# The order of the routed stage: layer by layer over both batches instead of batch by batch

## The chip, the cores and the metric

One core of a Trainium2 chip runs the kernel. The metric is the device time of one execution in microseconds (us), as the median of several runs. TensorE (PE) does the matmuls, VectorE (DVE), ScalarE (ACT) and GpSimd (POOL) the elementwise work, SyncE (SP) starts the transfers.

## The reference, cut to what matters

Two batches of 1,152 tokens of width 64 go through six steps: a token mixer joined with a text embedding (1,024 + 128 tokens), a masked attention, the routed network that the change touches, an attention of 8 heads with sigmoid weights, and a mixture of 8 experts. Each of the last four works on a normalized copy of h and adds its result to h. The routed network (HID is 128, 2 layers, 16 experts, tokens routed in 64 groups of 36):

```python
h = relu(flat @ Wi.T + bi)
for l in range(n_layers):
    shared = (einsum('nd,shd->snh', h, Ws[l]) + bs[l][:, None, :]).mean(axis=0)
    routed = zeros_like(h)
    for e in range(n_experts):
        ye = h @ Wr[l, e].T + br[l, e]
        routed = routed + where((route == e)[:, None], ye, 0.0)
    h = relu(shared + routed + h)
out = h @ Wo.T + bo
```

Layer 1 of a token needs only layer 0 of the same token; the two batches are independent here.

## The kernel before, in words

Each engine has its own list of instructions, written out in the order in which it runs; semaphores tie the lists together. Stages are named by letters: c is the masked attention, d the routed network, e the attention of 8 heads, f the mixture. Tokens stand in 18 tiles of 128 (9 per batch).

The routed stage works in chunks of 8 groups, 288 tokens (DG, DW). There are 8 chunks (NDC), 4 per batch (DBC), and each is done once per layer, so DSTEP lists 16 pairs (layer, chunk). Before, the order is: batch 0 layer 0, batch 0 layer 1, batch 1 layer 0, batch 1 layer 1. For each entry n of DSTEP:

- TensorE runs d_chunk(n) (L669 to L694): 2 matmuls with the shared weights over 288 tokens (L688), one for each half of the output, and 16 with the weights of the groups' experts (L692). Each matmul of 32-bit data is two instructions in the profile, so a chunk shows as 4 and 32. Layer 0 waits for the input's ReLU of its batch (d_h0), layer 1 for the ReLU of the same chunk (d_h1). The result lies in one of four banks of PSUM, n % 4.
- VectorE runs d_sum(n) (L1114): result plus bias of the groups, to SBUF.
- ScalarE runs a ReLU into the next layer's tile (L1384).

Between the chunks other work is put in at fixed places:

- Batch 1's normalization (norm_step "d", steps 0 to 6) runs on VectorE after the first d_sums, as D_NORM says: steps 0 and 1 are sum and centring (L380, L383), 2 squares (L387), 3 the sum of squares and the variance (L390, L392), 4 scales by the power that GpSimd computes (L322, then L399 for this stage or L395 for stage e), 5 and 6 split the result into two parts (L403, L406).
- D_TR_AT says after which chunks TensorE transposes batch 1 (L446, groups 3, 4, 5 of four, four and one tiles; the first of them waits for d_split, and group 5 uses the bank of group 3 again). ScalarE copies each group (L459).
- D_IN_AT says after which chunk d_input(1) multiplies batch 1 by the first weights (L368, L369; three products of 384 tokens, each followed by a ReLU on ScalarE, L1377; the third waits for the ReLU of the first).
- D_OUT_AT says after which chunk d_output(0) (L703) computes the stage's output of batch 0, and VectorE adds it to h (d_add(0), L1124).
- E_NORM_AT says after which d_sum the first normalization of stage e, for batch 0, starts: one step after each d_sum (steps 5 and 6 are empty for it).

After the last chunk come d_output(1) and d_output(2) for tiles 9 to 14 and 15 to 17, their adds (d_add(1), d_add(2)), each followed by the first normalization steps of its tiles, and then TensorE's transposes for stage e. These wait for batch 0's normalized tiles (e_xn) and for all three adds (h3 of 3); SyncE's loads of the mixture's weights (L292, L293) wait for the same three adds. Expert weights come in two parts, 40 groups and then 24; chunk 5 of layer 0 is the first to need the second part (L676).

Of the kernel before, what the change touches and what calls it, by code (L numbers as in the profile page):

```python
# [28 lines left out]
B = 2  # L29
# [10 lines left out]
LAYERS, EXPERTS = 2, 16  # L40
# [50 lines left out]
def program(nc, x_stack, w_stack, w_plain, w_factors, w_late, gamma_t, w_br, w_poly, ids, turns, route, w_route, out):  # L91
    with ExitStack() as ctx:
# [5 lines left out]
        def s(name):  # L98
            if name not in sems:
                sems[name] = ctx.enter_context(nc.semaphore(name))  # L100
            return sems[name]
# [116 lines left out]
        NORM_FIRST, NORM_STEPS = 4, 7  # L218
# [4 lines left out]
        NDC = GROUPS // DG  # L223
        DBC = NDC // B

        DSTEP = [(l, c) for b in range(B) for l in range(LAYERS) for c in range(b * DBC, (b + 1) * DBC)]
        NDS = len(DSTEP)
        D_NORM = ((0, 1), (2, 3), (), (4, 5), (6,))
        D_TR_AT, D_IN_AT = {5: (3, 4), 6: (5,)}, 6
        D_OUT_AT, E_NORM_AT = NDS // B, NDS // B + 1  # L230
        D_IN_BANK = (3, 4, 5, 6, 7, 6)
        D_OUTS = ((0, 9, 6), (9, 6, 5), (15, 3, 4))

# [67 lines left out]
        def tiles_of(st, n):  # L301
            t0, k = NORM_PARTS[st][n]
            return slice(t0, t0 + k)

        def nth(st, n):

            return sum(len(parts) for name, parts in NORM_PARTS.items() if name < st) + n + 1
# [65 lines left out]
        def norm_step(dve, st, b, i):  # L373


            t = tiles_of(st, b)
            n_t = t.stop - t.start
            n = nth(st, b)
            if i == 0:
                dve.reduce_sum(stat[:, 0, t], h[:, t, :], AX_X).then_inc(s("norm_sum"), 1)  # L380
            if i == 1:
                dve.wait_ge(s("norm_sum"), n)
                dve.scalar_tensor_tensor(out=xc[:, t, :], in0=stat[:, 0, t].unsqueeze(2).broadcast_to([P, n_t, D]),  # L383
                                         scalar=-1.0 / D, in1=h[:, t, :], op0=ALU.mult, op1=ALU.add).then_inc(s("norm_xc"), 1)
            if i == 2 and st != "c":
                dve.wait_ge(s("norm_xc"), n)
                dve.tensor_tensor(sq[:, t, :], xc[:, t, :], xc[:, t, :], ALU.mult).then_inc(s("norm_sq"), 1)  # L387
            if i == 3:
                dve.wait_ge(s("norm_sq"), n)
                dve.reduce_sum(stat[:, 1, t], sq[:, t, :], AX_X).then_inc(s("norm_ssq"), 1)  # L390
                dve.wait_ge(s("norm_ssq"), n)
                dve.tensor_scalar(stat[:, 1, t], stat[:, 1, t], 1.0 / D, EPS, ALU.mult, ALU.add).then_inc(s(st + "_var"), 1)  # L392
            if i == 4 and st in "ef":
                dve.wait_ge(s(st + "_rstd"), b + 1)
                dve.tensor_tensor(x2[:, t, :, :], xc[:, t, :].unsqueeze(2).broadcast_to([P, n_t, 2, D]),  # L395
                                  stat[:, 2, t].unsqueeze(2).unsqueeze(3).broadcast_to([P, n_t, 2, D]), ALU.mult).then_inc(s(st + "_xn"), 1)
            if i == 4 and st in "cd":
                dve.wait_ge(s(st + "_rstd"), b + 1)
                dve.tensor_tensor(xc[:, t, :], xc[:, t, :], stat[:, 2, t].unsqueeze(2).broadcast_to([P, n_t, D]),  # L399
                                  ALU.mult).then_inc(s("norm_xn"), 1)  # L400
            if i == 5 and st == "d":
                dve.wait_ge(s("norm_xn"), n)
                dve.tensor_copy(split[:, t, 0:D], xc[:, t, :]).then_inc(s("norm_xhi"), 1)  # L403
            if i == 6 and st in "cd":
                dve.wait_ge(s("norm_xhi"), n)
                dve.tensor_tensor(split[:, t, D:P], xc[:, t, :], split[:, t, 0:D].bitcast(F32),  # L406
                                  ALU.subtract).then_inc(s(st + "_split"), 1)
# [71 lines left out]
        def _(pe):  # L479
# [189 lines left out]
            def d_chunk(n):  # L669

                l, c = DSTEP[n]
                if n == 0:
# [95 lines left out]
            def pv(n):  # L770

                u, j = n // J, n % J
                b, _, pair = unit_of(u)
                t, first, last = b * J + j, n % WIN == 0, n % WIN == WIN - 1
                pe.wait_ge(s("e_sig"), n + 1)
                if u == 0:
                    values_read(t)
                if u == NCH * PAIRS:
                    pe.wait_ge(s("e_v_late"), j + 1)
                if first and n >= 2 * WIN:  # L780
                    pe.wait_ge(s("f_yb"), KT * (n // WIN - 1))
                for hd in range(2):
                    for r in range(2):
                        o = acc_banks(n // WIN)[r] * BANK
                        v = v_all[r * D:(r + 1) * D, t, (2 * pair + hd) * D:(2 * pair + hd + 1) * D]
                        m = pe.matmul(ps[hd * D:(hd + 1) * D, o:o + CH], v, pe_ring[r * D:(r + 1) * D, n % RING, hd, :],  # L786
                                      start=first, stop=last, skip_group_check=True)
                m.then_inc(s("e_pv"), 1)
# [156 lines left out]
        def _(dve):  # L945
# [164 lines left out]
            def d_sum(n):  # L1110

                l, c = DSTEP[n]
                dve.wait_ge(s("d_f"), n + 1)
                dve.tensor_tensor(res[:, c * DW:(c + 1) * DW].rearrange("p (g t) -> p g t", t=GT),  # L1114
                                  bank(n % 4, 0, DW).rearrange("p (g t) -> p g t", t=GT),
                                  bias_g[:, l, c * DG:(c + 1) * DG].unsqueeze(2).broadcast_to([P, DG, GT]),
                                  ALU.add).then_inc(s("d_z"), 1)

            def d_add(n):
                t0, k, bk = D_OUTS[n]  # L1120
                t, o = slice(t0, t0 + k), bk * BANK
                dve.wait_ge(s("d_hb"), 1 if n == 0 else 2)
                dve.wait_ge(s("d_o"), n + 1)
                dve.tensor_tensor(h[:, t, :], ps[:, o:o + k * D].rearrange("p (j d) -> p j d", d=D), h[:, t, :],  # L1124
                                  ALU.add).then_inc(s("h3"), 1)

            for n in range(NDS):
                d_sum(n)
                if n == 0:
                    dve.wait_ge(s("h2"), 2)  # L1130
                for i in D_NORM[n] if n < len(D_NORM) else ():
                    norm_step(dve, "d", 1, i)
                if n == D_OUT_AT:
                    d_add(0)
                    dve.wait_ge(s("h3"), 1)
                if 0 <= n - E_NORM_AT < NORM_STEPS:
                    norm_step(dve, "e", 0, n - E_NORM_AT)
            d_add(1)
            dve.wait_ge(s("h3"), 2)
            norm_first(dve, "e", 1)  # L1140
# [181 lines left out]
        def _(act):  # L1322
# [51 lines left out]
            def d_input(b):  # L1374
                for n in range(b * NCH, (b + 1) * NCH):
                    act.wait_ge(s("d_in"), n + 1)
                    act.activation(hid[0][:, n * CH:(n + 1) * CH], bank(D_IN_BANK[n], 0, CH), ACT.Relu, bias=plain[:, C_BI:C_BI + 1])\  # L1377
                       .then_inc(s("d_h0"), 1)

            d_input(0)  # L1380
            for n, (l, c) in enumerate(DSTEP):
                cols = slice(c * DW, (c + 1) * DW)
# [129 lines left out]
```

## Time and profile before

| | us |
|---|---|
| median of 3 runs | 533.56 (533.07 to 533.97) |
| the profiled execution | 531.03 |
| its span | 529.0 |
| TensorE busy in it | 477.3 (90%) |
| VectorE busy | 216.7 (41%) |
| ScalarE busy | 245.3 (46%) |
| GpSimd busy | 53.1 (10%) |
| mean granted clock of TensorE | 0.934 |

The profile is of one execution. Its times are counted from the start of the span. A busy share is a mean over six stages, so it doesn't say what a moved step costs; the order of time and the waits around the routed stage do. The granted clock is a share of 2.4 GHz: 1.00 is 2.4, 0.50 is 1.2.

### The profile page before, as it was taken

The page shows a single profiled execution, that of the slowest core. Times are in us where ns is not written, and L with a number is a line of the kernel's source. Part 1 is how long each engine was busy: PE and PEld are TensorE (multiplying, and loading weights), DVE is VectorE, ACT ScalarE, POOL GpSimd, SP SyncE. Part 2 cuts the span into 40 slices and gives each one's busy share as a digit, 9 for nine tenths or more (in the row PEclk, how much of TensorE's full clock was granted, in tenths as well). Part 3 has the DMA queues.
Part 4 walks back from the last instruction along what each step waited for, and adds up shares of the span by engine and source line. Part 5 has one row for each costly group of instructions (what it writes and reads, how often), then busy time and mean ns, then how long its engine had stood idle before and what let it go on. Part 6 is the DMA issues. An engine that isn't in the chain of part 4 may idle for free.

```text
span 529.0 us, 13411 instructions
## 1 busy us (share of the span) xinstructions
PE 477.3 (90%) x5790; PEld 273.0 (52%) x5790; DVE 216.7 (41%) x449; ACT 245.3 (46%) x358; POOL 53.1 (10%) x49
## 2 busy tenths in 40 slices
PE   5999477997789699999999999999999999999952
PEld 3645465653667455556455545544454455545532
DVE  6684643675606641112306230623062306230546
ACT  4000152443232355556575557555755575557510
POOL 1000110011201100000300030003000300030021
PEclk9899678997969799999999999999999999999965
DMA  8943333100000100000000000000000000000000
GB/s 304 307 121 100 105 94 100 40 1 1 2 1 2 44 1 2 1 2 2 1 1 10 2 2 2 10 1 2 1 10 2 1 2 11 1 1 2 9 1 7
DMA packets 14647, 17.42 MB, mean 33 GB/s; under 512 B 4016, under 2 KB 12608, under 8 KB 14528
## 3 DMA queue, kind: packets, MB, share of 16 engines
q1 hardware_dynamic: 14528, 16.59, 10.5%
q8 instruction: 45, 0.74, 0.6%
q14 instruction: 10, 0.08, 0.1%
q0 software_dynamic: 64, 0.00, 0.0%
HBM read 16.00 MB, written 0.59 MB: 31 GB/s over the span
## 4 chain that ended last, share of the span: by engine, by line
PE 76%; DVE 9%; issue 9%; POOL 2%; ACT 1%; DMA 1%; POOLq 1%; SPq 0%; DVEq 0%; ACTq 0%
PE ps L767 24%; PE ps L786 23%; PE ps L528 3%; PE ps L361 2%; PE ps L605 2%; PE ps L362 2%; PE ps L446 2%; PE ps L739 2%; PE ps L692 2%; POOL stat L322 2%; PE ps L730 1%; PE ps L638 1%; PE ps L688 1%; PE ps L832 1%; DMA plain<-w_plain 1%
## 5 line engine op out<-in xcount | busy, mean ns | idle before, releaser
L1405 ACT ACTIVATE big<-ps 128x768 f32<-128x768 f32 x216 | 175.0, 810 | 125.3 <-PE ps L767 124.1
L767 PE MATMUL ps<-big,x_t 64*64 64x384 f32 x1728 | 179.6, 485 | 0.3 <-DVE mid L1159 0.3
L786 PE MATMUL ps<-big,mid 64*64 64x384 f32 x1728 | 178.4, 482 | 0.0
L786 PEld LDWEIGHTS ps<-big,mid 64*64 64x64 f32 x1728 | 67.4, 133 | 71.9 <-issue 66.1
L767 PEld LDWEIGHTS ps<-big,x_t 64*64 64x64 f32 x1728 | 63.9, 133 | 53.4 <-issue 48.0
L322 POOL TENSOR_TENSOR stat<-stat 128x3 f32<-128x3 f32 (+2 forms) x13 | 16.3, 1255 | 418.8 <-DVE stat L392 418.8
L1153 DVE COPY big<-ps 128x384 f32<-128x384 f32 x24 | 13.4, 558 | 93.3 <-PE ps L730 93.3
L355 POOL TENSOR_TENSOR big<-small,big 128x24 f32<-128x24 f32 x6 | 25.0, 4165 | 33.4 <-DVE big L1212 33.4
L1367 ACT ACTIVATE mid<-ps,small 128x1152 f32<-128x1152 f32 (+7 forms) x18 | 16.0, 888 | 26.2 <-DVE small L1097 26.2
L446 PE MATMUL ps<-plain,halves 128*128 128x128 f32 x36 | 8.8, 416 | 15.5 <-DVE halves L406 15.1
L692 PEld LDWEIGHTS ps<-mid,big 128*64 128x64 f32 x512 | 20.0, 151 | 3.7 <-issue 1.5
L1097 DVE TENSOR_REDUCE small<-ps 128x1 f32<-128x1152 f32 (+7 forms) x18 | 16.8, 939 | 12.1 <-PE ps L644 12.0
L1266 DVE TENSOR_REDUCE raw<-big 128x64 f32<-128x576 f32 x18 | 21.1, 1172 | 0.6
L1418 ACT ACTIVATE big<-ps,plain 128x384 f32<-128x384 f32 x24 | 13.7, 578 | 14.9 <-PE ps L819 14.9
L605 PE MATMUL ps<-mid 128*64 128x512 f32 (+3 forms) x72 | 17.9, 567 | 2.8 <-DVE mid L1085 1.8
L692 PE MATMUL ps<-mid,big 128*64 128x36 f32 x512 | 19.2, 235 | 0.0
L1250 DVE TENSOR_TENSOR big<-ps,big 128x512 f32<-128x512 f32 x18 | 12.4, 690 | 15.8 <-PE ps L832 15.8
L1384 ACT ACTIVATE mid<-mid 128x288 f32<-128x288 f32 x16 | 7.0, 443 | 25.5 <-DVE mid L1114 25.5
L1159 DVE COPY mid<-ps 128x512 f32<-128x512 f32 x13 | 9.0, 690 | 21.7 <-PE ps L739 21.7
L1171 DVE SCALAR_TENSOR_TENSOR big<-ps,small,big 128x384 f32<-128x384 f32 x6 | 3.7, 618 | 32.7 <-ACT big L1412 32.7
L1331 ACT COPY big<-ps 20x256 f32<-20x256 f32 x1 | 0.4, 361 | 34.8 <-PE ps L522 34.8
L638 PE MATMUL ps<-halves 128*128 128x512 f32 (+3 forms) x34 | 13.8, 405 | 2.9 <-ACT mid L1367 2.3
(168 smaller groups left out, 523.7 us busy)
## 6 DMA issues: line engine op xcount, KB each, us to landing
big<-w_route SPq DMA_DIRECT2D x64, 128.0 KB, 2.1
mid<-gamma_t SPq DMA_DIRECT2D x8, 512.0 KB, 8.6
raw<-x_stack SPq DMA_DIRECT2D x4, 256.0 KB, 3.8
big<-w_factors SPq DMA_DIRECT2D x1, 832.0 KB, 15.6
out<-raw SPq DMA_DIRECT2D x6, 96.0 KB, 1.8
plain<-w_plain SPq DMA_DIRECT2D x1, 521.5 KB, 5.3
big<-w_stack SPq DMA_DIRECT2D x1, 292.0 KB, 2.6
big<-w_late SPq DMA_DIRECT2D x1, 256.0 KB, 3.0
```

The lines of the kernel that those rows point to most:

```text
L322: pool.tensor_tensor(stat[:, 2, t], stat[:, 1, t], stat[:, 3, t], ALU.pow).then_inc(s(st + "_rstd"), 1)
L355: pool.tensor_tensor(gate[1][:, t, :], base_e.unsqueeze(2).broadcast_to([P, KT, ME]), gate[0][:, t, :], ALU.pow).then_inc(s("f_exp"), 1)
L446: m = pe.transpose(bank(tr_bank(st, n), i * P, (i + 1) * P), tile, ident)
L605: m = pe.matmul(ps[r * D:(r + 1) * D, 6 * BANK:6 * BANK + k * P], vs[n % 3], pc_tiles[n % 3][:, r, 0:k, :], start=(j == 0), stop=(j == J - ...
L638: pe.matmul(ps[:, o + c0:o + c1], x_hl[:, (b * J + j) * P:(b * J + j + 1) * P], gc_hi[b][:, c0:c1], start=True, stop=False, skip_group_che ...
L692: m = pe.matmul(ps[k * D:(k + 1) * D, d0 + g * GT:d0 + (g + 1) * GT], wr[:, c * DG + g, l, k * D:(k + 1) * D], hid[l][:, o + g * GT:o + (g ...
L767: m = pe.matmul(ps[k * D:(k + 1) * D, o:o + CH], x, g_ring[u % GR][hd * D:(hd + 1) * D, :], start=True, stop=True)
L786: m = pe.matmul(ps[hd * D:(hd + 1) * D, o:o + CH], v, pe_ring[r * D:(r + 1) * D, n % RING, hd, :], start=first, stop=last, skip_group_chec ...
L1097: dve.reduce_max(small[:, n % 2:n % 2 + 1], ps[:, o:o + w], AX_X, negate=True).then_inc(s("c_max"), 1)
L1266: dve.reduce_sum(h[:, n, :], parts[i].rearrange("p e d -> p d e"), AX_X).then_inc(s("h5"), 1)
L1367: act.activation(pc[n % 3][:, 0:w], ps[:, o:o + w], ACT.Exp, bias=small[:, n % 2:n % 2 + 1], accum_out=small[:, 2 + n % 2:3 + n % 2]).then ...
L1405: act.activation(pe_ring[:, n % RING, :, :], ps[:, o:o + 2 * BANK].rearrange("p (h t) -> p h t", h=2)[:, :, 0:CH], ACT.Tanh, scale=0.5 * f ...
```

## The change

DSTEP now runs layer 0 for all 8 chunks and then layer 1 for all 8. The places of the other work follow: batch 1's normalization has its steps after the first four d_sums, all its transposes and d_input(1) stand after the fourth chunk, d_output(0) stands after entry 12 and not 8, and stage e's first normalization starts after entry 13 and not 9. Only three of its steps (0, 1, 2) then fit beside chunks, and a new loop runs the others behind the last d_sum, ahead of d_add(1).

```diff
-        DSTEP = [(l, c) for b in range(B) for l in range(LAYERS) for c in range(b * DBC, (b + 1) * DBC)]
+        DSTEP = [(l, c) for l in range(LAYERS) for c in range(NDC)]
         NDS = len(DSTEP)
-        D_NORM = ((0, 1), (2, 3), (), (4, 5), (6,))
-        D_TR_AT, D_IN_AT = {5: (3, 4), 6: (5,)}, 6
-        D_OUT_AT, E_NORM_AT = NDS // B, NDS // B + 1
+        D_NORM = ((0, 1), (2, 3), (4, 5), (6,))
+        D_TR_AT, D_IN_AT = {3: (3, 4, 5)}, 3
+        D_OUT_AT, E_NORM_AT = NDS - DBC, NDS - DBC + 1
@@
                 if 0 <= n - E_NORM_AT < NORM_STEPS:
                     norm_step(dve, "e", 0, n - E_NORM_AT)
+            for i in range(NDS - E_NORM_AT, NORM_STEPS):
+                norm_step(dve, "e", 0, i)
             d_add(1)
```

## Rows read from the trace of the kernel before

**Rows 1.** The page, part 4, shares of the chain by engine.
```profile
PE 76%; DVE 9%; issue 9%; POOL 2%; ACT 1%; DMA 1%; POOLq 1%; SPq 0%; DVEq 0%; ACTq 0%
```

**Rows 2.** TensorE in order of time: start, us, line, form, count [idle before <-releaser].
```profile
125.62 2.15 PE L446 MATMUL ps<-plain,halves 128*128 128x128 f32 x9 [1.97 <-DVE halves L406]
...
134.14 0.71 PE L688 MATMUL ps<-mid,plain 128*64 128x288 f32 x4 [0.44 <-ACT mid L1377]
...
135.55 0.71 PE L688 MATMUL ps<-mid,plain 128*64 128x288 f32 x4
...
141.74 1.11 PE L692 MATMUL ps<-mid,big 128*64 128x36 f32 x32
145.47 1.97 PE L446 MATMUL ps<-plain,halves 128*128 128x128 f32 x8 [2.62 <-DVE halves L406]
...
150.86 0.44 PE L368 MATMUL ps<-halves,w_hi 128*128 128x384 f32 x1 [0.93 <-ACT halves L459]
...
153.15 1.23 PE L688 MATMUL ps<-mid,plain 128*64 128x288 f32 x4
...
155.84 1.21 PE L688 MATMUL ps<-mid,plain 128*64 128x288 f32 x4
```

**Rows 3.** The chain of waits, in order of time: start, us, what ran.
```profile
138.07 0.67 DVE tmp L387
...
139.80 1.82 POOL stat L322
...
141.64 1.96 DVE tmp L399
...
144.75 0.68 DVE halves L406
```

**Rows 4.** ScalarE in order of time, the copies and the last ReLU of batch 1's input.
```profile
147.47 0.59 ACT L459 CAST halves<-ps 128x512 fp32r<-128x512 f32 x1 [0.27 <-PE ps L446]
...
150.56 0.25 ACT L459 CAST halves<-ps 128x128 fp32r<-128x128 f32 x1
...
153.26 0.58 ACT L1377 ACTIVATE mid<-ps,plain 128x384 f32<-128x384 f32 x1 [0.69 <-PE ps L369]
```

**Rows 5.** TensorE in order of time, the stage's end.
```profile
168.83 1.07 PE L692 MATMUL ps<-mid,big 128*64 128x36 f32 x32
171.20 1.27 PE L703 MATMUL ps<-plain,mid 128*64 128x64 f32 x36 [1.29 <-ACT mid L1384]
175.78 1.82 PE L446 MATMUL ps<-plain,xs 128*128 128x128 f32 x9 [3.31 <-DVE raw L1124]
```

**Rows 6.** VectorE and GpSimd in order of time, the stage's end.
```profile
167.10 1.81 POOL L322 TENSOR_TENSOR stat<-stat 128x9 f32<-128x9 f32 x1 [24.13 <-DVE stat L392]
...
168.95 1.36 DVE L395 TENSOR_TENSOR xs<-tmp,stat 128x1152 f32<-128x1152 f32 x1 [1.37 <-POOL stat L322]
170.22 0.82 DVE L1114 TENSOR_TENSOR mid<-ps,raw 128x288 f32<-128x288 f32 x2
172.24 0.56 DVE L1124 TENSOR_TENSOR raw<-ps,raw 128x384 f32<-128x384 f32 x1 [1.20 <-PE ps L703]
```

**Rows 7.** Windows: stretch, us, busy (instructions) by engine, granted clock, DMA share, GB/s.
```profile
69.50:73.70 4.20, 3.72 (x16) 3.24 (x17) 0.92 (x3) 1.70 (x4) 0.00 (x0) 0.50 0.32 94
73.70:77.00 3.30, 3.30 (x25) 2.95 (x24) 1.49 (x3) 2.22 (x6) 0.00 (x0) 0.99 0.31 84
...
125.00:131.80 6.80, 6.17 (x20) 3.08 (x20) 0.90 (x3) 2.14 (x5) 0.00 (x0) 0.50 0.00 1
...
145.50:148.90 3.40, 3.40 (x24) 2.58 (x26) 0.28 (x1) 1.61 (x3) 0.00 (x0) 0.51 0.00 0
...
152.30:159.10 6.80, 6.80 (x86) 5.39 (x88) 0.80 (x2) 1.29 (x3) 0.00 (x0) 0.50 0.01 2
...
176.20:182.90 6.70, 5.98 (x55) 4.20 (x57) 3.69 (x8) 3.99 (x7) 1.42 (x2) 0.50 0.27 86
```

**Rows 8.** SyncE's issues in order of time.
```profile
94.52 0.34 SPq L286 DMA_DIRECT2D big<-w_route  x1
```

## The prediction

> **What bounds the kernel now.** I read the page's chain of waits first: TensorE holds 76% of it and VectorE 9% [rows 1]. So a step counts if TensorE waits for it. The routed stage (I call its 16 work items chunks 0 to 15, by their place in DSTEP) runs from 134.1 us to the first transposes of the next stage at 175.8. In TensorE's order of time the reader is to see one chunk per 1.41 us, from 134.14 to 135.55 [rows 2]; then, behind chunk 5 (its last piece ends at 141.74 + 1.11 = 142.85), an idle 2.62 us until VectorE's L406 lets the transposes of batch 1 start at 145.47. After those come chunk 6, the last transpose, d_input(1) from 150.86, and chunk 7 from 153.15. The end of chunk 15 is at 168.83 + 1.07 = 169.90 [rows 5], the outputs follow at 171.20, and then TensorE is idle 3.31 us for VectorE's third add (L1124) before the transposes of the next stage at 175.78. The windows show that the granted clock is 0.50 after such waits (1.2 GHz instead of 2.4): from 125.0 to 131.8, from 145.5 to 148.9, from 152.3 to 159.1, and from 176.2 to 182.9 [rows 7].
>
> **The middle: what batch 1 no longer has beside it.** VectorE's normalization of batch 1 starts as before behind d_sum(0), and it is a chain. Step 2 starts at 138.07, the power on GpSimd at 139.80, step 4 at 141.64, step 6 at 144.75 and ends at 145.43 [rows 3]. The new D_NORM moves steps 4 and 5 from after d_sum(3) to after d_sum(2), and step 6 from after d_sum(4) to after d_sum(3). Before, d_sum(3) ran while VectorE waited for GpSimd, and d_sum(4) ran between steps 5 and 6. Now d_sum(3) takes the place of d_sum(4) and nothing else changes, so the release of the transposes stays at 145.4. The cover is what goes: only chunks 0 to 3 stand ahead of it, done at 134.14 + 4 x 1.415 = 139.80, so TensorE is idle for 5.67 us instead of 2.62. The wait for d_split holds everything queued behind it on TensorE, which is the transposes, d_input(1) and all twelve other chunks, and with them ScalarE's copies.
>
> Then three groups of transposes run, with nothing between them. Group 4 was copied by ScalarE from 147.47 on, 0.59 us long [rows 4]; group 5 reuses the bank of group 3, so it needs that group's copy, which is before 147.47, and its own copy of 0.25 us comes behind group 4's: all copied at 147.47 + 0.59 + 0.25 = 148.31. From there to work: before it was 150.81 (150.56 + 0.25) to the end of the last ReLU at 153.26 + 0.58 = 153.84 [rows 4], 3.03 us. Chunk 4 is now of batch 1, so unlike chunk 7 of before it waits for that last ReLU; TensorE starts 0.14 us behind it. That gives 151.5, and 151.9 if all of it runs at the low clock. I take 151.7.
>
> From 151.7 on there are 12 chunks at 1.415 (17.0) and d_output(0), 36 small matmuls; 36 such took 1.27 us [rows 5], with the drain of the last, for which I take off 0.2: 1.1. That is 18.1 us at the high clock. A chunk at the low clock takes 155.84 - 153.15 = 2.69 us [rows 2], so each microsecond of low clock costs 0.47. How long is it low? After work came back, the clock rose 3.4 us later (145.47 to 148.9) and 6.2 us later (125.62 to 131.8, rows 2 and 7), and the stretch around the ReLU wait lasted 6.8 us (152.3 to 159.1) [rows 7]. The bounds are 0 (it rose before chunk 4 and stays) and 6.8 us; I take 4.9, near the middle of the observed rises, which costs 2.3 us. Chunk 15 plus d_output(0) then end at 151.7 + 18.1 + 2.3 = 172.1, against 169.9: the middle costs 2.2 us (bounds -0.1 and 3.1).
>
> A rule to weigh here: the stretch 69.5 to 73.7, at 0.50, held 16 matmul rows that were only transposes, and behind it the clock was 0.99 [rows 7]. The Trainium skill (TensorE: Matmul & The Clock Gate, section Part 4: PE-mode transpose) says that transposes don't count as TensorE activity in the way matmuls do. By that rule the transposes from 145.5 can't bring the clock back, and low time among the chunks is at least 3.4 us; by the trace they can, and the bound of 0 stays. The difference is 1.6 us; the row contradicts the rule, yet my 4.9 would stand with either.
>
> The layer boundary itself is worth nothing on either side: chunk 4 of before (layer 1 after four chunks) started without a wait, and the new distance of eight is only longer. Late expert weights are now wanted at chunk 5 and not 9; SyncE issued the last load of them at 94.52 [rows 8], 59 us ahead, so this costs 0; if they were late, chunk 5 would wait.
>
> **The end: a normalization without cover.** Before, batch 0 of the next stage's normalization ran beside chunks 9 to 15: its power at 167.10 and its last step at 168.95, all under TensorE's work [rows 6]. Now batch 0's output comes at chunk 12, and steps 0, 1, 2 follow d_sum 13, 14, 15. So behind chunk 15's end (X) VectorE has, in series: d_sum(15) 0.48; step 2 to the power's start 1.73 (138.07 to 139.80 in rows 3, the same shapes); power 1.84; step 4, L395, 1.36 [rows 6]. Sum 5.41. Only then d_add(1), and from d_add(1) to the transposes 175.78 - 172.24 = 3.54 us of unchanged adds and first steps [rows 5, 6]. New: X + 8.95. Before: 175.78 - 169.90 = X + 5.88. The end costs 3.1 us. The outputs' matmuls (X + 1.3 to X + 2.3) lie under it. Every step is VectorE's or GpSimd's, in queue order, so what is queued behind step 4 (d_add(1), d_add(2), the first steps of tiles 9 to 17) all shift, and for d_add(2) wait TensorE's transposes and SyncE's two loads. Below 3.1 it goes only if the power or L395 is shorter than its row; L395 could grow as L399 did (1.96 for half the elements, beside GpSimd's add; rows 3), but GpSimd has nothing beside it here. Bounds 2.9 and 3.7.
>
> In the next stage TensorE starts colder (idle about 6.7 us, not 3.3). It was already at 0.50 from 176.2 to 182.9 [rows 7]. With rises 3.4 to 6.2 us after steady work begins (2.5 us behind the first transpose) the low stretch lasts 5.9 to 8.7 us against 6.9: -0.5 to +0.8, I take +0.2. After that nothing differs.
>
> **Sum.** 2.2 + 3.1 + 0.2 = 5.5 us. The profiled execution took 531.03 us (span 529.0); that gives 536.5. The median of the runs is 533.56, 2.5 us above it; on that footing I predict 539.1. Bounds added: low -0.1 + 2.9 - 0.5 = 2.3, high 3.1 + 3.7 + 0.8 = 7.6, that is 535.9 to 541.2.
>
> **Rivals.** (a) Only the middle counts: the end's normalization is absorbed by waits that VectorE has anyway (1.20 us before d_add(1), rows 6). Then about +2.4: 536.0. Against it: VectorE's idle there is short beside 5.41 us. (b) The clock is low for longer: 12.4 us among the chunks, twice the longest rise seen, instead of 4.9 (7.5 x 0.47 = 3.5), and 2 us longer in the next stage (0.9). Then 5.5 + 4.4 = +9.9: 543.5. For it: two longer idles; against: the twelve chunks are unbroken. (c) The other side, faster: the place is TensorE's clock. If the unbroken twelve chunks all run at 2.4 GHz (2.3 us less than my sum) and the clock doesn't fall across the end's wait, the 6.9 low microseconds of before cost nothing (6.9 x 0.47 = 3.2 less, and my 0.2 goes): 5.5 - 2.3 - 3.2 - 0.2 = -0.2, that is 533.4. It decides where both hold, and it is faster by more than can be missed only if chunk 4 also starts 1 us earlier: 532.4. Against it: 2.6 and 3.3 us of idle already brought 0.50, and both idles double. (d) The order hardly matters because TensorE's waits in both kernels are for a chain on VectorE that doesn't move: 533.6. True for the middle's release, but the work behind it is longer by four chunks.
>
> **Chances.** Forecast 0.77, (a) 0.08, (b) 0.08, (c) 0.03, (d) 0.04. Range 536.4 to 541.6: it holds the forecast's bounds but for the corner where every term is at its least, and leaves (a), (b), (c) and (d) out in part. About 0.2% (1.1 us) is what can be told from no change: faster 0.03, same 0.04, slower 0.93.
>
> **What would show it.** TensorE idle about 5.7 us before the transposes near 145.5; chunk 4 starting at 151.5 to 151.9 behind L1377; no wait at the layer boundary or at chunk 5; L322 and L395 of batch 0 behind chunk 15; TensorE idle some 6.7 us before the next stage's first transposes at about 181; the next stage from there of the old length. It is wrong if the transposes are released earlier than 145, if chunk 15 ends before 170.5, or if the first transposes of the next stage come before 179.

## The result and the profile after

| | before | changed |
|---|---|---|
| median, 20 runs each | 530.26 us | 537.76 us |
| the profiled execution | 531.03 us | 537.51 us |
| its span | 529.0 us | 535.3 us |
| mean granted clock | 0.934 | 0.934 |

The ratio of the changed kernel to the one before is 1.0103, with a 95% interval of 1.0073 to 1.0133: slower by 5.5 us (3.9 to 7.1) on 530.26. Two executions of before (542 us) and four of the changed kernel (545 to 546 us) ran disturbed, at a lower mean clock; they are in the medians and not in the ratio. By the ratio the changed kernel takes 530.26 x 1.0103 = 535.7 us, just below the range of the prediction (536.4 to 541.6), although the difference is the one forecast (5.5 us). The base had moved: the three runs known to the prediction had a median of 533.56, the twenty have 530.26.

TensorE in order of time, in the changed kernel (start, us, line, form, count, idle before it and what ended it), as in [rows 2, 5]:

```profile
136.20 0.71 PE L688 MATMUL ps<-mid,plain 128*64 128x288 f32 x4 [0.44 <-ACT mid L1379]
...
140.96 1.11 PE L692 MATMUL ps<-mid,big 128*64 128x36 f32 x32
147.52 2.27 PE L446 MATMUL ps<-plain,halves 128*128 128x128 f32 x9 [5.45 <-DVE halves L406]
150.33 0.69 PE L368 MATMUL ps<-halves,w_hi 128*128 128x384 f32 x1 [0.54 <-ACT halves L459]
...
153.75 1.23 PE L688 MATMUL ps<-mid,plain 128*64 128x288 f32 x4 [0.67 <-ACT mid L1379]
...
156.44 1.18 PE L688 MATMUL ps<-mid,plain 128*64 128x288 f32 x4
...
158.36 0.68 PE L688 MATMUL ps<-mid,plain 128*64 128x288 f32 x4
...
172.69 1.07 PE L692 MATMUL ps<-mid,big 128*64 128x36 f32 x32
...
182.66 2.15 PE L446 MATMUL ps<-plain,xs 128*128 128x128 f32 x9 [7.29 <-DVE raw L1124]
```

Four chunks, 5.45 us of idle time, the transposes and the input, then chunk 4 right behind the last ReLU (0.67 us), the other chunks, and 7.29 us of idle time before stage e's transposes. The idle time of 2.62 us in [rows 2] and that of 3.31 us in [rows 5] are these two. The chain of waits (start, us, what ran) at the end of the stage shows what fills the second:

```profile
174.27 0.68 DVE tmp L387
174.95 0.02 issue
174.97 0.77 DVE stat L390
175.74 0.02 issue
175.76 0.18 DVE stat L392
175.95 0.07 issue
176.01 1.82 POOL stat L322
177.83 0.02 issue
177.86 0.04 DVE xs L395
177.89 1.24 issue
179.13 0.56 DVE raw L1124
```

Batch 0's steps 2, 3 and the power are now on the chain, and L395 with them (from its start to that of the next instruction it takes 1.27 us, which this view splits into 0.04 and 1.24 of "issue"); in [rows 6] the power and L395 lay beside chunks. The windows (stretch, us, busy time and count by engine PE, PEld, DVE, ACT, POOL, then granted clock, DMA share, GB/s) give the clock:

```profile
17.60:24.40 6.80, 6.02 (x18) 4.92 (x18) 3.85 (x4) 0.00 (x0) 0.00 (x0) 0.50 1.05 233
55.20:75.60 20.40, 11.43 (x51) 10.44 (x51) 12.13 (x22) 5.12 (x9) 4.96 (x4) 0.50 0.33 98
...
147.40:157.50 10.10, 8.64 (x59) 6.17 (x59) 0.52 (x2) 3.40 (x7) 0.00 (x0) 0.50 0.01 2
177.90:188.10 10.20, 4.72 (x37) 3.70 (x41) 7.62 (x15) 3.41 (x6) 2.17 (x2) 0.50 0.18 57
```

The last two are the stretches at 1.2 GHz in the stage and behind it. The first two lie ahead of it, in code that the change doesn't touch, and are longer than in the first profile of before. So I cut every profile at four instructions that all kernels have (the start of the first chunk, the end of the last, the first transposes of stage e, and those of its batch 1) and subtract the rows' times:

| us | first chunk starts | it to the last chunk's end | on to e's transposes | on to those of batch 1 | rest of the span |
|---|---|---|---|---|---|
| before | 134.14 | 35.76 | 5.88 | 14.25 | 338.97 |
| changed | 136.20 | 37.56 | 8.90 | 13.71 | 338.93 |
| difference | 2.06 | 1.80 | 3.02 | -0.54 | -0.04 |

The spans differ by 6.3 us. The change made 4.28 of them; 2.06 came before the first instruction that it touches. Those were two executions; the interval of the ratio holds 4.28 as well as 5.5. So that the ratio gives just the 5.5 us of the forecast is in part luck: the stretches sum to 1.2 us less.

### The profile page after: what moved, and what is told of

It is laid out like the page before. It is cut to its first block, busy times and chain, and to the rows that moved or that the text cites. A ratio compares the mean times of both kernels' runs of the same rounds, so it can differ in the third digit from the quotient of the medians.

```text
span 535.3 us, 13410 instructions
## 1 busy us (share of the span) xinstructions
PE 478.6 (89%) x5790; PEld 274.9 (51%) x5790; DVE 217.1 (41%) x449; ACT 245.6 (46%) x358; POOL 53.3 (10%) x49
## 4 chain that ended last, share of the span: by engine, by line
PE 76%; DVE 9%; issue 9%; POOL 2%; ACT 1%; POOLq 1%; DMA 1%; SPq 0%; DVEq 0%; ACTq 0%
PE ps L767 24%; PE ps L786 23%; PE ps L528 3%; PE ps L361 3%; PE ps L605 2%; PE ps L692 2%; PE ps L362 2%; PE ps L446 2%; PE ps L739 2%; POOL stat L322 2%; PE ps L688 1%; PE ps L730 1%; PE ps L638 1%; PE ps L832 1%; PE ps L819 1%
## 5 line engine op out<-in xcount | busy, mean ns | idle before, releaser
L692 PEld LDWEIGHTS ps<-mid,big 128*64 128x64 f32 x512 | 18.8, 144 | 3.6 <-issue 1.0
L692 PE MATMUL ps<-mid,big 128*64 128x36 f32 x512 | 18.1, 229 | 0.0
L368 PE MATMUL ps<-halves,w_hi 128*128 128x384 f32 (+1 forms) x20 | 10.5, 524 | 6.8 <-DVE halves L957 5.3
```

What stands on the lines that cost most here:

```text
L692: m = pe.matmul(ps[k * D:(k + 1) * D, d0 + g * GT:d0 + (g + 1) * GT], wr[:, c * DG + g, l, k * D:(k + 1) * D], hid[l][:, o + g * GT:o + (g ...
```

## The experiments

All ratios are to the kernel before, run beside each on the same chip. The first three columns are stretches of the profile, cut as in the table above. In e2, e11 and e12 the first chunk starts late (at 141.98, 144.04 and 142.34 us). What follows the last cut is as long as in the others, so their stretches can be read beside them.

| | middle | end | to batch 1 of e | sum | ratio (95%) |
|---|---|---|---|---|---|
| before | 35.76 | 5.88 | 14.25 | 55.89 | 1 |
| changed | 37.56 | 8.90 | 13.71 | 60.17 | 1.0103 (1.0073 to 1.0133) |
| e1_end_only | 35.69 | 8.91 | 14.57 | 59.17 | 1.0078 (1.0043 to 1.0114) |
| e2_middle_only | 37.67 | 6.40 | 14.82 | 58.89 | 1.0068 (1.0038 to 1.0098) |
| e3_power_covered | 37.65 | 6.87 | 14.65 | 59.17 | 1.0074 (1.0038 to 1.0110) |
| e4_cover_back | 37.69 | 8.89 | 15.21 | 61.79 | 1.0096 (1.0067 to 1.0125) |
| e5_late_wait | 35.62 | 2.48 | 16.21 | 54.31 | 1.0025 (0.9987 to 1.0064) |
| e6_batch0_ahead | 29.29 | 5.87 | 14.29 | 49.45 | 0.9914 (0.9865 to 0.9964) |
| e7_ahead_late | 29.29 | 2.49 | 17.10 | 48.88 | 0.9879 (0.9837 to 0.9920) |
| e8_fill_middle | 39.07 | 8.89 | 14.01 | 61.97 | 1.0162 (1.0114 to 1.0210) |
| e9_fill_both | 39.09 | 15.37 | 12.49 | 66.95 | 1.0236 (1.0194 to 1.0277) |
| e10_before_filled | 32.72 | 8.59 | 12.50 | 53.81 | 0.9966 (0.9922 to 1.0010) |
| e11_ahead_filled | 29.30 | 8.60 | 12.50 | 50.40 | 0.9894 (0.9858 to 0.9930) |
| e12_fill_both_short | 34.25 | 8.89 | 12.53 | 55.67 | 1.0068 (1.0030 to 1.0107) |
| e13_before_fill_short | 34.17 | 5.88 | 12.53 | 52.58 | 0.9924 (0.9879 to 0.9969) |
| e14_ahead_fill_short | 29.29 | 5.86 | 12.53 | 47.68 | 0.9914 (0.9877 to 0.9950) |

For three kernels the sum of the columns and the ratio disagree by more than the interval: e5_late_wait (1.6 us less than before by the columns, 0.7 less to 3.4 more by the ratio), e12_fill_both_short (0.2 less, against 1.6 to 5.7 more) and e14_ahead_fill_short (8.2 less, against 2.7 to 6.5 less). The rest of the span is the same in all profiles, so the gap lies ahead of the first chunk, or in executions whose stretch was another than in the one profiled; which, no run shows. The account of the causes below rests on the stretches. The ratios tell only larger differences.

### The two places apart

**e1_end_only**: the kernel before, with

```diff
-        D_OUT_AT, E_NORM_AT = NDS // B, NDS // B + 1
+        D_OUT_AT, E_NORM_AT = NDS - DBC, NDS - DBC + 1
...
+            for i in range(NDS - E_NORM_AT, NORM_STEPS):
+                norm_step(dve, "e", 0, i)
             d_add(1)
```

> Chunks run batch by batch and batch 1's normalization, transposes and input stay as before; only batch 0's output, its add and the first normalization of stage e move behind the chunk at place 12, with the steps left over run behind the last one. Theory 1 (two places lose their cover, and the costs add): from the end of the last chunk to the first transposes of stage e 8.9 us instead of 5.9, the kernel 3.0 us slower than before, the middle of the stage as before (transposes of batch 1 after 2.6 us of idle time). Rival 1 (the lower clock of TensorE makes the whole difference, the lost cover none): the end costs under 1 us. Rival 2 (the two costs are not separate): the kernel is as slow as the changed one, 4.8 us above before.

Measured: the end takes 8.91 us, the middle is that of before, the ratio is 1.0078 (4.1 us; 2.3 to 6.0). The end's price is 3.03 us and stands alone. So rival 1 falls, and by the stretches rival 2 too: 3.3 us in sum against the changed kernel's 4.28. The interval of the ratio alone would still hold rival 2's 4.8.

**e2_middle_only**: the changed kernel, with

```diff
-        D_OUT_AT, E_NORM_AT = NDS - DBC, NDS - DBC + 1
+        D_OUT_AT, E_NORM_AT = NDS - DBC, NDS // B + 1
```

> The changed kernel, but the first normalization of stage e, for batch 0, starts after the entry at place 9 as before. It then reads h before batch 0's routed output is added, so this output is left out of what stage e normalizes; instructions and their number are the same. Theory 1: the middle alone is left: TensorE waits 5.5 us for the transposes of batch 1, the end of the stage is 5.9 us as before, and the kernel is 1.8 us slower than before. Rival 1 (clock alone): the kernel is slower by all of 4.8 us if the low clock in the middle is the cause. Rival 2 (the waits for the late add of batch 0's output cost something of their own): the end stays above 7 us.

Measured: middle 37.67 (1.91 more than before), end 6.40, ratio 1.0068 (3.6 us; 2.0 to 5.2). The middle's price is as in the changed kernel. The end has 0.5 us more than before, because VectorE's step 4 now delays the last d_sums; the outputs wait 1.82 us and not 1.29. The value of 1.8 us that was expected for the whole is just below the interval, and the 3.0 us that the columns sum to lie inside it.

**e3_power_covered**: the changed kernel, with

```diff
-            for i in range(NDS - E_NORM_AT, NORM_STEPS):
+            for i in range(NDS - E_NORM_AT, NORM_FIRST):
                 norm_step(dve, "e", 0, i)
...
             norm_first(dve, "e", 1)
+            norm_second(dve, "e", 0)
             d_add(2)
```

> The changed kernel, but step 4 of batch 0's normalization (the one that waits for GpSimd's power) runs behind the add and first steps of tiles 9 to 14, which fill the wait. Theory 1 (the end is one chain on VectorE and GpSimd): the 1.9 us in which VectorE waits for the power are gone, the end of the stage takes 7.0 us and not 8.9, the kernel is 1.9 us faster than the changed one, 2.9 us slower than before. Rival 1 (clock): the end's chain is not what TensorE pays for; no difference from the changed kernel. Rival 2 (the add waits for TensorE's second output anyway): the gain is under 1 us.

Measured: the end is 6.87 us, 2.03 less than in the changed kernel. So the end is one chain on VectorE and GpSimd, and the wait for the power is a part of it that other adds can fill. Of the gain 0.94 us was given back in the next column, where the clock stayed low for longer. The ratio is 1.0074 (3.9 us more than before, where 2.9 were expected), and its interval overlaps with that of the changed kernel; only the stretch shows the gain clearly.

### Cover or clock in the middle

**e4_cover_back**: the changed kernel, with

```diff
-        DSTEP = [(l, c) for l in range(LAYERS) for c in range(NDC)]
+        DSTEP = [(0, 0), (0, 1), (0, 2), (0, 3), (1, 0), (1, 1), (1, 2), (0, 4), (0, 5), (0, 6), (0, 7), (1, 3), (1, 4), (1, 5), (1, 6), (1, 7)]
-        D_TR_AT, D_IN_AT = {3: (3, 4, 5)}, 3
+        D_TR_AT, D_IN_AT = {5: (3, 4), 6: (5,)}, 6
```

> The changed kernel with three chunks of layer 1 of batch 0 put back ahead of batch 1's layer 0, and batch 1's transposes and input at their old places (5 and 6). The end of the stage stays as in the changed kernel, and so does the chunk behind the input's last ReLU, which is one of batch 1. Theory 1: TensorE waits 2.6 us and not 5.5 for the transposes; the wait for the ReLU stays; the middle costs under 1 us, and the kernel is about 1 us faster than the changed one. Rival 1 (the wait for the ReLU is what costs in the middle): no difference from the changed kernel.

Measured: the wait for the transposes is 2.62 us again, and the middle is 37.69, no shorter than 37.56. The theory that the cover alone counts missed here. The windows of this kernel:

```profile
142.80:146.10 3.30, 3.21 (x20) 2.40 (x20) 0.76 (x3) 1.98 (x4) 0.00 (x0) 0.50 0.00 0
146.10:149.50 3.40, 2.17 (x35) 1.60 (x33) 0.46 (x1) 1.22 (x4) 0.00 (x0) 1.00 0.00 0
149.50:159.70 10.20, 9.42 (x112) 7.33 (x114) 1.09 (x3) 1.90 (x4) 0.00 (x0) 0.50 0.01 2
159.70:169.20 9.50, 9.50 (x256) 8.28 (x254) 4.65 (x9) 2.66 (x6) 0.00 (x0) 1.00 0.02 3
```

The clock rose at 146.1, in the middle of the transposes and copies, where there was little to speed up, and fell again at 149.5 for 10.2 us, through three chunks. In the changed kernel it was low through waits and only 3.75 us of chunks (153.75 to 157.5). What the three covering chunks saved, the clock took for the most part. Rival 1, the wait for the ReLU, had the number right (no difference). The wait itself is 0.67 us, a third of the 1.93 by which this middle is longer than that of before. The same wait of 0.67 us stands in e6_batch0_ahead and e12_fill_both_short below, with the clock at 1.00 behind it, so alone it doesn't bring the clock down; whether it kept it down for longer here, no run shows.

**e6_batch0_ahead**: the kernel before, with

```diff
-        D_TR_AT, D_IN_AT = {5: (3, 4), 6: (5,)}, 6
+        D_TR_AT, D_IN_AT = {7: (3, 4, 5)}, 7
```

> The opposite of the change in the middle: the order of chunks as before, but all eight chunks of batch 0 run ahead of batch 1's transposes and input (place 7 for both), so that VectorE's chain has the longest cover. Theory 1 (cover counts): the chunks end at 145.5, when the chain ends, so TensorE has no wait for the transposes (2.6 us less), but the copies and ReLUs of batch 1 stand open (about 2.5 us); with a clock that stays high the eight chunks of batch 1 start about 5 us earlier than before; 2 to 5 us faster. Rival 1 (clock alone, and it falls anyway): under 1 us either way.

Measured: middle 29.29, 6.5 us less than before; ratio 0.9914 (4.6 us; 1.9 to 7.2). The windows of this kernel:

```profile
132.80:144.20 11.40, 11.40 (x288) 10.26 (x288) 8.82 (x15) 2.19 (x5) 3.18 (x2) 1.00 0.01 3
144.20:149.40 5.20, 2.99 (x18) 1.94 (x15) 0.92 (x3) 3.97 (x9) 0.00 (x0) 1.00 0.00 0
149.40:162.00 12.60, 12.55 (x324) 10.89 (x324) 7.25 (x13) 2.66 (x6) 1.81 (x1) 1.00 0.02 4
```

Eight chunks (288 instructions) end as VectorE's chain ends. TensorE is busy for 2.99 of the 5.2 us of copies and ReLUs that now stand open, and the clock is 1.00 throughout. The first chunk of batch 1 starts 16.70 us behind the first chunk of all instead of 21.70, the 5 us that were expected; the other 1.5 are the low clock that before still had until 159.1.

**e8_fill_middle**, **e9_fill_both** and **e10_before_filled** put matmuls of no use ahead of the waits, so that TensorE is busy in them:

```diff
+            def fill(count, bk):
+                for _ in range(count):
+                    pe.matmul(bank(bk), plain[:, K_WS:K_WS + HID], plain[:, 0:BANK], start=True, stop=True)
...
+                if n == min(D_TR_AT):
+                    fill(12, 4)
                 if n in D_TR_AT:
                     pe.wait_ge(s("d_split"), 2)
...
             d_output(2)
+            fill(16, 2)
```

The first has only the fill in the middle (12), the second both (12, 16), the third is the kernel before with 5 and 7.

> The changed kernel with 12 matmuls of no use (128 x 128 by 512 columns, about 0.44 us each at the high clock, into a free bank) ahead of TensorE's wait for batch 1's transposes: they fill the 5.45 us and delay nothing. Theory 2 (what a wait in the middle costs is the wait itself plus the low clock it brings; the clock's part is the larger): the wait is as long as before in time, but the clock stays at 1.00 through transposes and chunks, the middle (first chunk to the end of the last) takes 37.6 - 4.8 = 32.8 us, the kernel is 4 to 5 us faster than the changed one, about as fast as the kernel before. Theory 1 (the lost cover alone counts): under 1 us gained.

> As e8_fill_middle, with 16 such matmuls also ahead of the wait before stage e's first transposes (7.3 us). Theory 2: the clock stays at 1.00 there too, and the way from the first transposes to those of batch 1 is shorter than 13.7 to 14.3 us by the low time that it held, at most 2 to 3 us, less where the values wait for their copies and not for TensorE; 1 to 3 us faster than e8. Rival: that way is bound by VectorE's and ScalarE's copies; no difference from e8.

> The kernel before with the same kind of matmuls in its two waits, 5 in that of 2.62 us and 7 in that of 3.31 us. Theory 2: the low clock after both waits goes (10.2 us in the middle, 6.8 in the next stage), and the kernel is 4 to 7 us faster than before; the changed kernel filled in the same way (e9_fill_both) stays slower than this one by what the lost cover itself costs, 3 us at the end and 2 to 3 in the middle. Theory 1: under 1 us gained.

Measured: all three ran over their waits, as this row of e8_fill_middle shows (TensorE in order of time):

```profile
140.85 10.57 PE L709 MATMUL ps<-plain 128*128 128x512 f32 x24
```

Two instructions make one matmul, so one took 0.88 us and not 0.44. The transposes of batch 1 start 16.20 us behind the first chunk instead of 11.32. Of these 4.88 us, 3.37 come back: from the transposes to the last chunk's end it takes 22.87 us instead of 26.24. That is the price of the low clock in the middle of the changed kernel. In e10_before_filled, which ran over by 1.70, the same way takes 19.69 instead of 24.43: 4.74 us in the kernel before. Where the wait ahead of stage e is filled too, the way from e's transposes to those of batch 1 is 12.50 (e10_before_filled) instead of 14.25 and 12.49 (e9_fill_both) instead of 13.71. The expectations for the totals missed in all three (e8_fill_middle was to be faster than the changed kernel and is slower, 1.0162), because the matmuls ran over; so the totals say nothing on the mechanism.

**e12_fill_both_short** and **e13_before_fill_short** repeat this with numbers that fit the waits: 6 and 8 in the changed kernel, 3 and 3 in the one before.

```diff
-                    fill(12, 4)
+                    fill(6, 4)
...
-            fill(16, 2)
+            fill(8, 2)
```

> The changed kernel with matmuls of no use in both waits, now 6 and 8 of them, as one took 0.88 us (24 instructions in 10.57 us, two each) and not 0.44: 5.3 us in the wait of 5.45, 7.0 us in that of 7.29. Theory 2 (in the middle the low clock that follows the wait is the larger part of the cost): transposes of batch 1 start 11.3 us behind the first chunk as in the changed kernel, and from there to the end of the last chunk it takes 22.9 us, as in e8_fill_middle, instead of 26.2; the next stage takes 12.5 us to its second group of transposes instead of 13.7; together 4.5 us faster than the changed kernel, so as fast as the kernel before. Theory 1 (cover alone): no difference from the changed kernel.

> The kernel before with 3 such matmuls in each of its two waits (2.6 us in 2.62 and in 3.31). Theory 2: 4.7 us less from batch 1's transposes to the last chunk's end and 1.7 us less in the next stage (the sizes that e10_before_filled showed), with nothing delayed: 6.4 us faster than before. Against e12_fill_both_short, where the low clock is gone as well, it is faster by the lost cover alone: the 3.0 us of the end and 2 to 3 us in the middle.

Measured, e12_fill_both_short: the transposes start at 11.33, the middle is 34.25 (3.31 less than in the changed kernel; 22.92 from the transposes on, as expected), the next stage takes 12.53 (1.18 less). Its columns sum to 55.67, where before has 55.89; the ratio is 1.0068 (1.0030 to 1.0107), 1.9 us below that of the changed kernel, with intervals that overlap. "As fast as before" holds for the stretch and not for the measured whole. Its windows show the clock:

```profile
142.40:153.60 11.20, 11.16 (x156) 7.33 (x156) 8.20 (x13) 1.77 (x4) 3.17 (x2) 1.00 0.01 1
153.60:159.90 6.30, 4.55 (x53) 3.32 (x55) 0.01 (x1) 2.91 (x6) 0.00 (x0) 1.00 0.00 0
159.90:176.50 16.60, 16.60 (x436) 14.42 (x434) 7.12 (x14) 4.87 (x11) 0.00 (x0) 1.00 0.02 4
185.50:198.00 12.50, 10.78 (x153) 5.89 (x153) 7.35 (x14) 8.37 (x14) 1.82 (x2) 1.00 0.16 48
```

The waits of the changed kernel between the copies and for the last ReLU are still there (TensorE is busy for 4.55 of the 6.3 us), and the clock stays at 1.00.

e13_before_fill_short half missed: the next stage gained 1.72, but the middle only 1.59 of 4.7. Its windows:

```profile
133.20:149.70 16.50, 15.18 (x271) 11.75 (x272) 9.50 (x16) 4.92 (x12) 3.18 (x2) 1.00 0.01 2
149.70:156.50 6.80, 6.78 (x84) 5.39 (x86) 0.73 (x2) 1.37 (x3) 0.00 (x0) 0.50 0.01 2
156.50:167.30 10.80, 10.80 (x284) 9.31 (x280) 6.96 (x13) 2.66 (x6) 1.81 (x1) 1.00 0.01 3
```

The clock stayed up through the filled wait and fell 5.2 us after the transposes began, behind the small waits for copies and the ReLU, as it did in [rows 7] at 152.3. Such small waits stand in e12_fill_both_short and e6_batch0_ahead too, and there it didn't fall; what made the difference, no run shows, and each profile is one execution. So for before without low clock the value has to be put together: 11.33 to the transposes and 19.69 behind them (e10_before_filled) is 31.0. Against the 34.25 of e12_fill_both_short the lost cover in the middle costs 3.2 us. By this sum the real kernels differ by only 1.8, because the low clock cost the one before 4.7 and the changed one 3.3. The 4.7 rest on e10_before_filled alone, in which the transposes start 1.70 us late; no kernel measured has the 31.0. By the same sum, the 6.5 us that e6_batch0_ahead gained (29.29 against 35.76) are 4.7 of clock and 1.7 of cover.

### The end, and the best order

**e5_late_wait**: the kernel before, with

```diff
-            pe.wait_ge(s("h3"), 3)
             for g in range(3):
                 transpose_group(pe, "e", g)
...
                 if t >= 3:
                     values_read(t - 3)
+                if t == 2:
+                    pe.wait_ge(s("h3"), 3)
                 values(t, V_PAIR[t % 3])
```

**e7_ahead_late** has this and the line of e6_batch0_ahead.

> The kernel before, with TensorE's wait for all three adds moved from ahead of stage e's first transposes to ahead of the values of the third tile, the first to use a bank that the adds read. Theory 1 (the end of the stage is a wait on VectorE's adds): the transposes start right behind the last output, about 3 us earlier; VectorE is busy with adds and first steps until the same time, so the first copy of a unit comes 1.9 us earlier at most; the kernel is 1 to 2 us faster than before. Rival: TensorE's clock falls as before and VectorE's chain holds the next copies; no difference.

> Both of the above: all of batch 0 ahead and the late wait for the adds. Theory 1: the two gains add, as they stand at two places: 3 to 7 us faster than before. Rival: one of them is taken back by the clock in the next stage: not faster than the better of the two alone.

Measured, e5_late_wait: the transposes start 3.40 us earlier and 1.96 us are given back behind them, which leaves 1.58 with the middle's 0.14; the ratio is 1.0025 (0.9987 to 1.0064), no difference that can be told. VectorE in order of time shows why most of the gain can't reach TensorE:

```profile
177.32 0.17 DVE L392 TENSOR_SCALAR stat<-stat 128x3 f32<-128x3 f32 x1
177.40 0.55 DVE L1154 COPY big<-ps 128x384 f32<-128x384 f32 x1
177.87 1.34 DVE L1178 TENSOR_REDUCE small<-x_t 128x1 f32<-128x1152 f32 x1
179.13 1.28 DVE L1160 COPY mid<-ps 128x512 f32<-128x512 f32 x2
```

It has no gap up to the copies of values that TensorE waits for. The whole missed its expectation of 1 to 2 us, and the rival, no difference, fits it. e7_ahead_late gains 6.5 in the middle and 0.5 at the end; its ratio, 0.9879 (0.9837 to 0.9920), is the lowest measured: 6.4 us less than before (4.2 to 8.6).

**e11_ahead_filled** and **e14_ahead_fill_short** are e6_batch0_ahead with `fill(7, 2)` and `fill(3, 2)` behind d_output(2).

> All chunks of batch 0 ahead of batch 1's transposes (as e6_batch0_ahead) and 7 matmuls of no use in the wait before stage e's first transposes. Theory 2: the middle as in e6_batch0_ahead (29.3 us, no low clock), and the low clock of the next stage (6.8 us) gone too: 1 to 3 us faster than e6_batch0_ahead, about as fast as or faster than e7_ahead_late. Rival: the next stage's start is bound by copies; no difference from e6_batch0_ahead.

> All of batch 0 ahead of batch 1's transposes, with 3 such matmuls (2.6 us) in the wait of 3.31 us at the end. Theory 2: 6.5 us less in the middle as in e6_batch0_ahead, 1.7 us less in the next stage: 8 us faster than before, the fastest of all. Rival: without its late wait the next stage's start is bound by VectorE, and it is no faster than e6_batch0_ahead.

Measured: in both the next stage takes 12.5 us instead of 14.29, and in e14_ahead_fill_short the fill delays nothing (the end is 5.86 us), so the low clock and not VectorE's copies had made up the difference. The first loses 2.73 us by running over. The second has the shortest stretch of all, 47.68 us (8.2 less than before, as expected). Its ratio, 0.9914, is 4.6 us and not 8, and isn't lower than those of e6_batch0_ahead and e7_ahead_late: the intervals of all four kernels with this order overlap, and the runs don't rank them. All four beat both kernels.

### Why the base moved

**e0_before_again** is the kernel before, unchanged.

> The kernel before, unchanged, against itself. Theory A (one execution of the same kernel can run longer than another by TensorE's clock in the stages ahead of the routed one, so three runs can lie 4 to 5 us off the usual time): its times fall into groups near 529 and 533.5, and the stretches at 1.2 GHz in its profile are at other places or of other length than in the first profile. Theory B (the difference is between chips or days): all runs of this call lie in one group, within 1 us.

Measured: median 529.93, ratio 0.9994 (0.9962 to 1.0027); one run at 533.18 stands among seven at 528.4 to 530.0, and four lie at 537 to 541.5. The stage and what follows are the same to 0.03 us as in the first profile, and its first chunk starts at 132.87 instead of 134.14. Windows of this execution:

```profile
17.60:24.40 6.80, 6.01 (x32) 3.81 (x31) 5.51 (x6) 0.00 (x0) 0.00 (x0) 1.00 1.04 246
53.00:57.00 4.00, 4.00 (x35) 3.81 (x35) 2.39 (x5) 0.58 (x1) 0.00 (x0) 1.00 0.39 102
```

and of the first profile of the same kernel:

```profile
19.60:23.00 3.40, 3.40 (x10) 2.18 (x11) 2.54 (x3) 0.00 (x0) 0.00 (x0) 0.57 0.93 179
53.70:57.00 3.30, 3.30 (x16) 3.22 (x16) 1.20 (x3) 0.58 (x1) 0.00 (x0) 0.55 0.31 90
```

The same instructions ran at 2.4 GHz in one execution and mostly at 1.2 GHz in the other. Over the seventeen profiles the first chunk starts between 131.56 us (e4_cover_back) and 144.04 us (e11_ahead_filled), though no kernel changes anything ahead of it, while the rest of the span behind the last cut is 338.90 to 338.99 us in all of them. Ahead of the first chunk the mean granted clock was 0.91 in e4_cover_back and 0.81 in e11_ahead_filled. So theory A holds for where the spread comes from. The twenty times of before agree: twelve between 528.3 and 531.5, six between 533.0 and 534.0, two near 542. All three that the prediction knew were of the six. The changed kernel's twenty have nine between 533.1 and 535.9 and seven between 537.5 and 539.6. Group against group, by medians, the change costs 4.9 and 4.6 us, between the 4.28 of the profiles and the 5.5 of the ratio; this split was made after the times were known. What decides in an execution which of them it is, no run shows.

## Why the prediction was right or wrong

- **The footing (failed).** This is the step that put the prediction out of its range. The step "on that footing I predict 539.1" put the sum on a median of 533.56 that was 3.3 us above that of twenty runs. The profiled execution (531.03), which stood beside it and disagreed by 2.5 us, was the nearer of the two: 531.03 + 5.5 = 536.5. The range took in bounds for each term of the change and none for the base, and the result by the ratio, 535.7, fell 0.7 us out of it. The runs showed in its place a base of 530.26, in two groups (near 529 and 533.5) by the clock ahead of the stage.
- **The release of batch 1's transposes (right).** It is 11.32 us behind the first chunk, against 11.33. The idle time was 5.45 us, forecast 5.67.
- **Copies, ReLUs and chunk 4 (right).** Forecast 17.6 us behind the first chunk, measured 17.55.
- **The low clock among the chunks (mis-sized).** I took 4.9 us; it was 3.75 (153.75 to 157.5). Chunks 4 and 5 took 2.69 and 1.92 us instead of 1.415 each, 1.8 us in all where the sum has 2.3; the work behind chunk 4's start took 18.2 us without that, forecast 18.1. So the middle cost 1.80 us and not 2.2. The sum also doesn't say what the 1.80 are made of: by the fills, a lost cover of about 3.2 us, less 1.4 because the low clock cost the kernel before 4.7 us and the changed one 3.3.
- **The transposes and the clock (open in part).** In the changed kernel the stretch with the transposes, 147.5 to 149.8, did not bring the clock back, and it rose only at 157.5; in e4_cover_back it rose at 146.1, 3.2 us after transposes began, with chunk instructions among them. Neither is transposes alone, so neither settles the rule of the Trainium skill (TensorE: Matmul & The Clock Gate, section Part 4: PE-mode transpose) that was weighed; the row at 69.5 in [rows 7] stays the one that speaks against it.
- **The layer boundary and the late weights (right).** From 153.75 to 173.76 TensorE's rows have no wait.
- **The end (right).** Forecast 8.95 us, measured 8.90; 3.0 us of cost, forecast 3.1; e1_end_only shows it alone. The idle time in it is 7.29 us, forecast 6.7: the outputs ended 1.6 us behind the last chunk and not 2.3.
- **The next stage (wrong in sign, small).** Forecast +0.2, measured -0.54 in the profile of the changed kernel, but +0.3 in e1_end_only with the same wait of 7.29 us: so the forecast's single value had no hold here; the sum of the three terms came to 4.28 us in the profiles, forecast 5.5.
- **Rivals.** (a) fell with e1_end_only: the end does cost 3.0 us. Its number, 536.0, is nonetheless nearest to the 535.7 that came, by accident, since it stood on the same base that was 3.3 us too high. (b) and (c) were both about the clock; it rose after 3.75 us of chunks, earlier than in (b), and fell again in the end's wait, against (c). (d) fell: the release didn't move, and the work behind it was longer.

## What to carry to other kernels

A wait on TensorE can cost its own length and then the clock: in this stage a wait of 2.6 us and the small ones behind it were followed by low clock that cost 4.7 us. So put independent work ahead of a wait until the wait is gone; half the cover may return nothing (e4_cover_back), the whole returned 6.5 us of the stretch with one line (e6_batch0_ahead; 4.6 us by the ratio, 1.9 to 7.2). Before adding terms to a median, look at whether the profiled execution agrees with it, cut the span where the change begins and ends, and give the base a range of its own.

## What the runs showed of the hardware

- An fp32 matmul of 128 x 128 by 512 columns takes 0.88 us at 2.4 GHz (24 instructions, two per matmul, in 10.57 us); I had planned with 0.44.
- Identical instructions ahead of the stage took 131.6 to 144.0 us in seventeen executions (mean granted clock 0.91 in the shortest, 0.81 in the longest), while what lies behind the last cut took the same to 0.1 us.
- A filled wait of 2.6 us didn't keep the clock up through the short waits behind it: in e13_before_fill_short it was 1.00 until 149.7 and 0.50 for 6.8 us after. With the wait of 5.45 us filled (e12_fill_both_short) it was 1.00 from the first chunk to the last.
